# One-hot graph convolution on one core: the first six quads gathered as raw rows of x, and half of the left one-hots made by ScalarE

### What does this kernel compute?

```python
def _cgconv(x, src, dst, edge_attr, Wf, bf, Ws, bs, gamma, beta, rmean, rvar):
    z = jnp.concatenate([x[dst], x[src], edge_attr], axis=-1)
    msg = jax.nn.sigmoid(z @ Wf + bf) * jax.nn.softplus(z @ Ws + bs)
    n = x.shape[0]
    summed = jax.ops.segment_sum(msg, dst, num_segments=n)
    cnt = jax.ops.segment_sum(jnp.ones((dst.shape[0],), x.dtype), dst, num_segments=n)
    out = summed / jnp.maximum(cnt, 1.0)[:, None]
    out = (out - rmean) * jax.lax.rsqrt(rvar + BN_EPS) * gamma + beta
    return out + x
...
h = jnp.maximum(_layernorm(x, axis=-1), 0.0)
h1 = _cgconv(h, src, dst, edge_attr_64, ...)   # weights of layer 1
out = x + _cgconv(h1, src, dst, edge_attr_64, ...)   # weights of layer 2
```

### What does the change do?

Layer 1's first six quads (24 tiles) don't gather from b_table. GpSimd gathers their rows of x itself, in the prologue, with 24 indirect DMAs. VectorE takes their statistics, VectorE and ScalarE normalize them (quads 2 and 4 by ScalarE), TensorE transposes them, and the two engines copy them back through the ReLU. In the loop, TensorE multiplies each such tile by the node weights into the same PSUM accumulation as the left-right product, so that z is only copied. The slots serve the quads from the seventh on.

In every quad of both layers, ScalarE makes the first half of the left one-hot (Abs of the difference, then Relu of one minus that), and VectorE only the second.

In the prologue, the iotas and the identity move from GpSimd to VectorE, the negation of the gate weights and the zeroing of acc from GpSimd to ScalarE, the spread of the flag from GpSimd to TensorE, and the first copies of the edge weights from VectorE to ScalarE. The loop that adds the bias to the a rows is unrolled, with the statistics of the raw rows between its rounds.

```diff
+SQUARE_ROOT = "sqrt_and_others"
+R = 6
+RAW = R * TQ
...
+        half_z = ps_z[1].rearrange("p (h t) z -> p h (t z)", h=2)
+        raw_bank = [ps_t[:], ps_n[:], half_z[:, 0], half_z[:, 1]]
...
-        IOTAS = 5 + SINGLE + 2
+        IOTAS = 2 + SINGLE + 2
+        BY_ACT = (2, 4)
+        BACK_BY_ACT = (1, 3, 5)
         ACT_GROUPS = 3
         DVE_GROUPS = NG - ACT_GROUPS
 
+        def slot(m):
+
+            return (m - R) % SL
...
+            sp.dma_start(raw_i[:], src_first).then_inc(raw_i_in, 16)
...
-            nc.gpsimd.memset(ident[:], 0.0).then_inc(iota_ready, 1)
-            nc.gpsimd.iota(iota_i[:], pattern=[[1, P]], base=0, channel_multiplier=0).then_inc(iota_ready, 1)
-            nc.gpsimd.iota(part_i[:], pattern=[[0, 1]], base=0, channel_multiplier=1).then_inc(iota_ready, 1)
             nc.gpsimd.memset(ones_bf[:], 1.0).then_inc(iota_ready, 1)
             nc.gpsimd.memset(ones_row[:], 1.0).then_inc(iota_ready, 1)
             starts = [0] + [GQ * (q + 1) for q in DUE] + [GQ * (QUADS - 2), GROUPS]
             for k in range(SINGLE + 2):
                 passed = k if k <= SINGLE else SINGLE + 2
                 nc.gpsimd.memset(complete[:, starts[k]:starts[k + 1]], float(P * passed)).then_inc(iota_ready, 1)
-            pool.wait_ge(iota_ready, IOTAS)
-            nc.gpsimd.affine_select(out=ident[:], in_=ident[:], compare_op=ALU.not_equal, fill=1.0, base=0,
-                                    pattern=[[-1, P]], channel_multiplier=1).then_inc(ident_ready, 1)
-            pool.wait_ge(w_in, W_LOADS)
-            for k, gate_columns in enumerate((w_node[:, :, :, 0, :], w_edge[W:P, :, 0, :], bias[:, :, 0, :])):
-                nc.gpsimd.tensor_scalar(gate_columns, gate_columns, -1.0, None, ALU.mult).then_inc(w_ready, 1)
-                pool.wait_ge(w_ready, k + 1)
-            pool.wait_ge(worst_ready, 1)
-            nc.gpsimd.partition_all_reduce(worst_all[:], worst[:], P, RMAX).then_inc(worst_spread, 1)
-            nc.gpsimd.memset(acc[:], 0.0).then_inc(acc_zero, 1)
+            pool.wait_ge(raw_i_in, 16)
+            for q in range(R):
+                for t in raw_tiles(q):
+                    nc.gpsimd.indirect_dma_start(
+                        raw[:, t, :], None, x,
+                        bass.IndirectOffsetOnAxis(ap=raw_i[:, t:t + 1], axis=0)).then_inc(raw_in[q], 16)
             pool.wait_ge(idx_in, IDX_LOADS)
 
             def layer(l, sorted_edges):
 
                 def fast():
-                    for n in range(QUADS):
+                    for n in range(0 if l else R, QUADS):
                         m = n + l * QUADS
-                        if n == 0 and l == 0:
+                        if n == R and l == 0:
                             pool.wait_ge(b_out, 16 * len(STORES))
-                        elif n == 0:
+                        elif l == 1 and n == 0:
                             for i in range(NS):
                                 pool.wait_ge(staged_out[i], 32 * len(range(i, SINGLE, NS)))
                             pool.wait_ge(rest_b_out, 32)
-                        if m >= SL:
+                        if m >= SL + R:
                             pool.wait_ge(z_ready, m - SL + 1)
                         for k in range(tiles(m)):
                             t = n * TQ + k
                             nc.gpsimd.indirect_dma_start(
-                                gath(m % SL)[:, k, :], None, b_tables[l],
-                                bass.IndirectOffsetOnAxis(ap=src_i[:, t:t + 1], axis=0)).then_inc(gath_in[m % SL], 16)
+                                gath(slot(m))[:, k, :], None, b_tables[l],
+                                bass.IndirectOffsetOnAxis(ap=src_i[:, t:t + 1], axis=0)).then_inc(gath_in[slot(m)], 16)
...
-            for c in range(2 * CH):
-                s, c = (1, c) if c < CH else (0, c - CH)
+            for i in range(2 * CH):
+                if i == CH // 2:
+                    copied_out(4)
+                    pe.wait_ge(worst_ready, 1)
+                    nc.tensor.matmul(ps_s[1][0:1, 0:P], worst[:], ident[:],
+                                     start=True, stop=True).then_inc(worst_spread, 1)
...
+            def turn_raw(q):
+
+                if q >= len(raw_bank):
+                    pe.wait_ge(raw_back[q - len(raw_bank)], 1)
+                pe.wait_ge(raw_normed[q], TQ)
+                for k, t in enumerate(raw_tiles(q)):
+                    tr = nc.tensor.transpose(raw_bank[q % len(raw_bank)][:, k * P:(k + 1) * P], raw[:, t, :], ident[:])
+                tr.then_inc(raw_turned, 1)
+
+            for q in range(R):
+                turn_raw(q)
+
             def product(k):
 
                 pe.wait_ge(nodes_ready, k + 1)
@@ -613,14 +661,25 @@
                 def z_products(n):
 
                     m = n + l * QUADS
+                    pe.wait_ge(low_ready, m + 1)
                     pe.wait_ge(hots_ready, m + 1)
                     pe.wait_ge(edge_in[m % ES], loads(m))
                     pe.wait_ge(win_in[m % ES], loads(m, GQ))
                     if m >= 2:
                         pe.wait_ge(z_ready, m - 1)
+                    from_raw = l == 0 and n < R
+                    if from_raw:
+                        pe.wait_ge(raw_back[n], 1)
+                        if n == 1:
+                            pe.wait_ge(raw_back[2], 1)
+                            pe.wait_ge(raw_back[3], 1)
                     for k in range(tiles(m)):
                         mm = nc.tensor.matmul(ps_z[m % 2][:, k, :], left[:, m % ES, k * P:(k + 1) * P],
-                                              right[:, m % ES, k // TG, :], start=True, stop=True)
+                                              right[:, m % ES, k // TG, :], start=True, stop=not from_raw)
+                        if from_raw:
+                            mm = nc.tensor.matmul(ps_z[m % 2][:, k, :], raw[:, n * TQ + k, :],
+                                                  w_node[:, 0, 1].rearrange("p j f -> p (j f)"),
+                                                  start=False, stop=True)
...
+            act.wait_ge(w_in, W_LOADS)
+            for gate_columns in (w_node[:, :, :, 0, :], w_edge[W:P, :, 0, :], bias[:, :, 0, :]):
+                nc.scalar.activation(gate_columns, gate_columns, ACT.Copy, scale=-1.0).then_inc(w_ready, 1)
...
+            act.wait_ge(w_ready, 3)
+            for j in range(ES):
+                mv = nc.scalar.copy(right[W:P, j], w_edge[W:P, 0].rearrange("p j f -> p (j f)").unsqueeze(1)
+                                    .to_broadcast((FE, GQ, Z)))
+            mv.then_inc(right_ready, 1)
+            act.wait_ge(ident_ready, 1)
+            nc.scalar.copy(acc[:].rearrange("p s n -> p (s n)"), zero[:].to_broadcast((P, 2 * NP)))\
+                .then_inc(acc_zero, 1)
+            act.preload_act_table_set(SQUARE_ROOT)
+            act.wait_ge(raw_var_ready, 1)
+            nc.scalar.activation(raw_rstd[:], raw_var[:], ACT.Sqrt).then_inc(raw_root, 1)
+            act.preload_act_table_set(LOG_EXP)
+            act.wait_ge(raw_shift_ready, 1)
+            for q in BY_ACT:
+                for t in raw_tiles(q):
+                    nc.scalar.activation(raw[:, t, :], raw[:, t, :], ACT.Relu, bias=raw_shift[:, t:t + 1],
+                                         scale=raw_rstd[:, t:t + 1]).then_inc(raw_normed[q], 1)
+            for q in BACK_BY_ACT:
+                act.wait_ge(raw_turned, q + 1)
+                nc.scalar.activation(raw_flat(q), raw_bank[q % len(raw_bank)], ACT.Relu).then_inc(raw_back[q], 1)
...
+                def left_low(m):
+
+                    n = m % QUADS
+                    low = left[0:W, m % ES, 0:TG * P]
+                    act.wait_ge(dst_in[m % ES], loads(m))
+                    if m >= ES:
+                        act.wait_ge(z_mm, m - ES + 1)
+                    nc.scalar.activation(low, dst_b[:, m % ES, 0:TG * P], ACT.Abs,
+                                         bias=target[:, n * GQ:n * GQ + 1], scale=-1.0).then_inc(low_far, 1)
+                    act.wait_ge(low_far, m + 1)
+                    nc.scalar.activation(low, low, ACT.Relu, bias=1.0, scale=-1.0).then_inc(low_ready, 1)
 
                 def logs(n):
 
@@ -791,11 +886,15 @@
                     nc.scalar.activation(ps_soft[:, 0:t], lnz[:, h, 0:t, F:Z], ACT.Ln, bias=1.0).then_inc(ln_ready, 1)
 
                 def fast():
+                    left_low(l * QUADS)
                     if l == 0:
                         act.wait_ge(hots_ready, 1)
                         targets(nc.scalar, ES)
+                    left_low(l * QUADS + 1)
                     for n in range(QUADS):
                         logs(n)
+                        if n + 2 < QUADS:
+                            left_low(n + 2 + l * QUADS)
...
+            nc.vector.memset(zero[:], 0.0)
+            link(nc.vector.memset(iota_f[:, 0:1], 0.0))
+            for i in range(7):
```

(147 more changed lines are left out.)

### Where does the old version spend its time?

How to read it: one execution, slowest core, us unless ns; L and a number is a source line. 1 busy time by engine, 2 the same in 40 slices (tenths; PEclk the granted TensorE clock), 3 DMA queues, 4 the chain that set the end, 5 groups by cost and what they waited for, 6 DMA issues and landing times. The chain is left out here.

```text
span 1049.7 us, 17742 instructions
## 1 busy us (share of the span) xinstructions
PE 797.4 (76%) x3844; PEld 626.2 (60%) x3844; DVE 861.7 (82%) x1867; ACT 583.6 (56%) x873; POOL 754.3 (72%) x821
## 2 busy tenths in 40 slices
PE   4687778877788878788858777777777777776776
PEld 3566656766566556566636655556556556565665
DVE  7679888888888889879976788778878888887876
ACT  4257555555565565547625555555555555555654
POOL 2677777777777777777727777777777777777773
PEclk9889887689889899889987788887888887898886
DMA  5967666676667677767736666666666666666662
GB/s 157 311 194 207 193 182 185 187 202 195 190 192 202 190 209 203 197 181 211 221 116 186 191 185 181 188 187 181 189 184 194 183 191 186 193 187 180 197 192 72
DMA packets 121843, 198.62 MB, mean 189 GB/s; under 512 B 26705, under 2 KB 71302, under 8 KB 121734
## 3 DMA queue, kind: packets, MB, share of 16 engines
q0 software_dynamic: 37536, 102.55, 35.9%
q1 hardware_dynamic: 68758, 69.59, 22.4%
q10 hardware_dynamic: 15440, 25.31, 7.8%
HBM read 182.63 MB, written 14.71 MB: 188 GB/s over the span
## 5 line engine op out<-in xcount | busy, mean ns | idle before, releaser
L622 PE MATMUL ps_z<-right,left 128*128 128x256 f32 x1564 | 477.0, 459 | 46.5 <-DVE hot L1036 24.5
L505 POOL DMA_INDIRECT work<-b_table,src_i x398 | 377.0, 947 | 130.4 <-issue 118.2
L505 POOL DMA_INDIRECT gath_high<-b_table,src_i x384 | 363.3, 946 | 117.0 <-issue 116.7
L784 ACT ACTIVATE work<-work 128x1024 f32<-128x1024 f32 x196 | 206.7, 1055 | 417.4 <-DVE work L977 411.7
L622 PEld LDWEIGHTS ps_z<-right,left 128*128 128x128 f32 x1564 | 339.8, 228 | 120.9 <-DVE hot L1036 38.1
L645 PE MATMUL ps_s<-hot,msg 128*128 128x64 f32 x1564 | 246.2, 302 | 184.7 <-DVE msg L998 184.5
L645 PEld LDWEIGHTS ps_s<-hot,msg 128*128 128x128 f32 x1564 | 226.4, 213 | 258.4 <-DVE msg L998 254.3
L977 DVE TENSOR_TENSOR work<-ps_z,work 128x1024 f32<-128x1024 f32 x100 | 121.3, 1213 | 70.0 <-issue 47.2
L1026 DVE SCALAR_TENSOR_TENSOR left<-dst_b,target,ps_s 64x256 f32<-64x256 int32 x392 | 168.0, 465 | 0.1
L977 DVE TENSOR_TENSOR work<-ps_z,gath_high 128x1024 f32<-128x1024 f32 x96 | 117.1, 1220 | 61.5 <-issue 52.9
L986 DVE SCALAR_TENSOR_TENSOR ps_t<-ps_t,work 128x512 f32<-128x512 f32 x196 | 135.9, 693 | 10.1 <-issue 3.4
(11 more groups left out here) (92 smaller groups left out, 251.1 us busy)
## 6 DMA issues: line engine op xcount, KB each, us to landing
left<-in_edge_t SPq DMA_DIRECT2D x196, 128.0 KB
right<-a_table SPq DMA_DIRECT2D x392, 64.0 KB
dst_b<-in_dst_row ACTq DMA_DIRECT2D x193, 128.0 KB
work<-b_table,src_i POOLq DMA_INDIRECT x398
gath_high<-b_table,src_i POOLq DMA_INDIRECT x384
b_table<-stage SPq DMA_DIRECT2D x21, 128.0 KB, 3.2
a_table<-stage SPq DMA_DIRECT2D x21, 128.0 KB, 3.3
b_table<-work SPq DMA_DIRECT2D x4, 640.0 KB, 3.4
```

The costliest lines, as they stand in the source:

```text
L505: nc.gpsimd.indirect_dma_start(gath(m % SL)[:, k, :], None, b_tables[l], bass.IndirectOffsetOnAxis(ap=src_i[:, t:t + 1], axis=0)).then_inc ...
L622: mm = nc.tensor.matmul(ps_z[m % 2][:, k, :], left[:, m % ES, k * P:(k + 1) * P], right[:, m % ES, k // TG, :], start=True, stop=True)
L784: nc.scalar.activation(lnz[:, h, 0:t], z[:, h, 0:t], ACT.Exp).then_inc(exp_ready, 1)
```

### What were the times without the change?

| | us |
|---|---|
| median of 3 runs | 1051.16 |
| lowest, highest | 1050.14, 1051.92 |
| profiled execution, its own time | 1051.47 |
| profiled execution, span | 1049.7 |

### What did the forecast say?

GpSimd's gathers were taken to bound both layers: 1051 us, less 30 for 24 gathers off its chain, plus 2 for a later start and 4 for little room in the other engines, gave 1027 us, between 1019 and 1043.

### What happened to the run time?

Run time went down by 2.7%.

| | before | after |
|---|---|---|
| median, us | 1050.88 (4 runs) | 1022.72 (4 runs) |
| lowest to highest, us | 1050.14 to 1051.92 | 1019.94 to 1024.65 |
| profiled execution, span, us | 1049.7 | 1022.8 |

The change makes the kernel 2.7% faster: the ratio is 0.9729, with a 95% interval from 0.9704 to 0.9754. That is 28.2 us of median, and 26.9 us between the spans of the two traces.

What follows compares the result with a forecast made beforehand.

Steps and rivals of the forecast that it cites:

- What bounds the kernel: Both layers: GpSimd's gathers set the pace, 5.0 us a quad; 24 gathers off layer 1's chain save 30 us.
- When the table gathers start: Prologue: raw gathers begin at about 8.6 us and end near 39, so the table gathers start 2 us late.
- Whether the other engines keep up: Layer 1: first z product at about 58 us, seventh quad near 94; the engines then fit into 4.4 us a quad.
- the head start: Layer 1: GpSimd's lead in gathers, which the other engines must follow with little left over; 4 us subtracted for that.
- Layer 2: Second layer: it has as many gathers as before and stays at its length.
- The way to the other side: Layer 1: TensorE's clock falls, ScalarE delays z, quads take 4.9 us; layer 2 slightly slower: 1056 us; slower has chance 0.06.

### Why was the prediction right, and which of its terms were off?

The prediction was 1027 us, in a range from 1019 to 1043, and 1022.7 us was measured. Its mechanism held, and two terms of its sum had the wrong size.

**What bounds the kernel: right.** The prediction took GpSimd, not VectorE with the highest busy share, as the engine that sets the pace, since a gather costs 0.95 us and 0.30 us pass to the next, without a pause, and a quad has four. This is the main cause of the measured outcome. Between the two traces, layer 1's chain of table gathers got shorter by 30.0 us (from 488.1 to 458.1 us), which is 24 gathers of 1.25 us. With those 24 gathers issued again, and all else of the change kept, the kernel took 1.0012 of the time before (0.9997 to 1.0026). Without the one-hot split, the change gave 0.9732 of it, against 0.9729 with it; the split alone gave 1.0007 (0.9991 to 1.0023), although it took 70 us of busy time from VectorE. The Trainium skill, DMA: Bandwidth & Descriptors, Issuing engine by pattern, names GpSimd as the engine for indirect transfers. In this trace all of the gathers are indeed on it. The DMA engines are not what bounds them: their mean busy share is about 0.7 in the same stretches in which GpSimd never pauses.

**When the table gathers start: the step was mis-sized.** The prediction charged 2 us, on the ground that GpSimd could begin its raw gathers only at 8.6 us, where its first iota had begun, and would be done with them near 39 us. They began at 2.69 us and were done at 32.5 us. The 7.6 us ahead of the iota were no start-up of the engine that a gather shares. The first table gather came 3.9 us later, at 40.85 us, for another reason: it waited 8.3 us for b_table's stores, and the table was late. With the raw gathers held until x had landed, the weights were in use 2.4 us earlier and the last store of the table was issued at 33.1 us, where it was 33.2 us before the change and 35.7 us with it. So 2.5 us of the delay are the raw gathers' load on the DMA engines while x and the weights come in; from 10 to 20 us the DMA engines' busy share was 1.04, where it was 0.51 before the change. The Trainium skill, DMA: Bandwidth & Descriptors, Queues, rings and completion order, says that each DMA engine takes turns between the queues that have work for it; the later landings agree with that, though no run here separates the turns from plain bandwidth. The other 1.4 to 1.5 us are the landing of that last store, which took 4.9 us instead of 3.4 us, and still 4.8 us with the raw gathers held; what made it slower stays open. The change also puts the flag's product among the products of the b rows (from 29.0 us), and ScalarE's copies wait 0.57 us for it. That wait was still there with the gathers held, but the first store was then 0.6 us earlier than before the change, and so the last one was no later.

**Whether the other engines keep up: right, and with more room than allowed for.** The prediction had the first z product at 58 us and the seventh quad near 94 us, and then 4.4 us for each of the others. The trace has the product at 56.03 us, the first copy of z at 62.66 us (57.92 for the first add before) and the seventh quad's add at 88.8 us:

```profile
56.03 1.19 PE L677 MATMUL ps_z<-right,left 128*128 128x256 f32 x2 [2.13 <-DVE hot L1183]
...
62.66 1.23 DVE L1122 COPY work<-ps_z 128x1024 f32<-128x1024 f32 x1 [6.12 <-PE ps_z L680]
```

The six quads with twice the matmuls took 26.2 us from the first copy to the seventh quad's add, 4.4 us each, where the prediction had about 6. It expected VectorE at 3.5 and ScalarE at 3.8 us a quad, and the loop did 4.0 us a quad from 120 to 200 us, with VectorE busy 76.0 and ScalarE 74.6 of the 80 us. The 3.5 us did not come out. At a granted clock of 1.00 the adds of z came 4.02 us apart in the kernel before (80.70 to 100.80 us; the prediction had read 3.9 us from the count of matmuls) and 3.91 us apart with the change (99.95 to 123.42 us). With the one-hot split alone they were 3.91 us apart too (80.98 to 104.46 us), and with the change less the split 4.02 us (100.13 to 156.41 us). So 0.43 us less one-hot on VectorE made a quad only 0.11 us shorter. A likely reason, read from the trace and tested by no run, is that ScalarE is now nearly as full as VectorE (92% against 95% in that stretch): it is idle for 0.16 us ahead of each quad's first operation, and the z product waits 0.94 us for its one-hot.

```profile
109.65 1.99 PE L677 MATMUL ps_z<-right,left 128*128 128x256 f32 x8 [0.94 <-ACT left L864]
```

ScalarE's two new operations cost 0.91 us, where 0.86 us had been estimated. From about 235 us on VectorE waits for gathers again, so the head start was all spent long before the end of layer 1. The 4 us that the prediction took off the gain, for a head start not quite used up, were the second wrong size: that term was 0. Even with both one-hots on VectorE, where a quad took 4.1 us from 100 to 200 us, the ratio was the same.

**Layer 2: right.** It has as many gathers as before and took 503.1 us from its first gather to the end, against 504.0.

**The way to the other side: it did not come, and its clock moved the other way.** It was that denser work would lower TensorE's clock and stretch a quad to 4.9 us. From 120 to 200 us the kernel before had a mean granted clock of 0.80 at 5.0 us a quad, between the levels of 1.2 and 2.4 GHz, and the kernel after 1.00, the full 2.4 GHz, at 4.0 us a quad. So the catching up met a faster TensorE. The Trainium skill, TensorE: Matmul & The Clock Gate, Part 1, describes the lower level (1.2 GHz) as the default that activity releases; this pair of windows agrees, though no run here sets the clock apart from the pace.

The terms as measured, in the spans: 30.0 us off the chain, 3.9 us back at its start, nothing for the head start, 0.8 us less in the rest, and so 26.9 us. The forecast was 24 us.

### What carries over to other kernels?

Look for the engine that never pauses, with the time between its instructions counted, before the one with the highest busy share: GpSimd was busy 72% of the span, with 0.30 us between its gathers, and set the pace of it, VectorE was busy 82% and had slack. Work at the head of such a chain that waits for an intermediate result can be started from the raw input instead: 24 of 782 gathers, moved into a stretch where the engine had idled, gave 27 us, though each needed a second product, a normalization and a transpose. Relief for an engine off the chain was worth nothing by itself here, and a head start is worth having only if the others' pace, without waits, is faster than the chain's; that pace can be read in a stretch where the chain is ahead.

### What did the runs show that was not expected?

- An indirect gather can start at 2.69 us, though the first iota of the kernel before started only at 8.60 us, after 7.64 us that the trace calls issue.
- TensorE's granted clock was higher under the denser load. From 100 to 150, 150 to 200 and 200 to 250 us it was 1.00 in the kernel after, and 0.89, 0.77 and 0.81 in the kernel before; from 250 to 300 us, when the loop after waited for gathers again, it was 0.86 after and 0.92 before.
- 24 gathers of 64 KB each, issued beside the first loads, put off the use of the last weights by 2.3 us (12.28 to 14.55 us); with the gathers held back it was 12.16 us.
- Half of the left one-hots, moved from VectorE to ScalarE, took 0.43 us a quad from VectorE but made a quad that waits for no gather only 0.11 us shorter (3.91 against 4.02 us, at a granted clock of 1.00). ScalarE's busy share was 92% then.
